# Dense part of a graph layer widened from 1536 to 1792 nodes

### What does this kernel compute?

```python
def sage_conv(x, src, dst, pW, pb, lW, lb, rW):
    msg = jax.nn.relu(x @ pW + pb)[src]
    agg = jax.ops.segment_sum(msg, dst, num_segments=N)
    deg = jax.ops.segment_sum(jnp.ones((src.shape[0],), msg.dtype), dst, num_segments=N)
    mean = agg / jnp.maximum(deg, 1.0)[:, None]
    out = mean @ lW + lb + x @ rW
    nrm = jnp.maximum(jnp.linalg.norm(out, axis=-1, keepdims=True), EPS_NORM)
    return out / nrm
```

### What does the change do?

The dense matrix gets 1792 columns, in passes of 256, 512, 512 and 512, so a layer has 196 dense steps in place of 147. The steps are dealt out by columns done and end with chunk 60. The gathered part begins at tile 219 in place of 187: 563 tiles and 71 chunks a layer. The matrix takes 229 cell writes in place of 197, of which 44 stand behind the last attention gather, in place of 32. Zeroing uses rows of 896 in place of 512 zeros, and the scratch for counting duplicates moves down by two blocks.

```diff
-DENSE = 1536
-HALF = 512
-PASSES = DENSE // HALF
+PASS_COLS = [256, 512, 512, 512]
+PASSES = len(PASS_COLS)
+PASS_AT = [sum(PASS_COLS[:part]) for part in range(PASSES)]
+DENSE, HALF = sum(PASS_COLS), max(PASS_COLS)
 DENSE_BLOCKS = DENSE // P
-PASS_BLOCKS = HALF // P
...
-COUNT_ROOT = 36
-ZEROS = 512
+COUNT_ROOT = 34
+ZEROS = 896
...
-ZERO_FROM, BUILD_FROM, LATE_CELLS = 1, 60, 32
+ZERO_FROM, BUILD_FROM, LATE_CELLS = 1, 60, 44
...
-DENSE_LAST = 64
+DENSE_LAST = 60
+
+def part_of(col):
+    return max(part for part in range(PASSES) if PASS_AT[part] <= col)
+
+def cols_done(d):
+    part, some = divmod(d, BLOCKS)
+    return PASS_AT[part] * BLOCKS + some * PASS_COLS[part] if part < PASSES else DENSE * BLOCKS
 
 def steps_done(q):
-    if q >= DENSE_LAST:
-        return STEPS
-    return DENSE_EARLY + (STEPS - DENSE_EARLY) * (q + 1) // DENSE_LAST
+    early = cols_done(DENSE_EARLY)
+    cols = min(DENSE * BLOCKS, early + (DENSE * BLOCKS - early) * (q + 1) // DENSE_LAST)
+    return max(d for d in range(STEPS + 1) if cols_done(d) <= cols)
...
-                sp.dma_start(m.a_rows[:, k, :], m.adj[j * P:(j + 1) * P, half * HALF:(half + 1) * HALF]).then_inc(s[f"stream{k}"], 16)
+                sp.dma_start(m.a_rows[:, k, 0:PASS_COLS[part]],
+                             m.adj[j * P:(j + 1) * P, PASS_AT[part]:PASS_AT[part] + PASS_COLS[part]]).then_inc(s[f"stream{k}"], 16)
...
-                    last = nc.tensor.matmul(m.ps[:, 2 + half, :], m.m_rows[:, k, half * P:(half + 1) * P], m.a_rows[:, k, :],
+                    last = nc.tensor.matmul(m.ps[:, 2 + half, 0:cols], m.m_rows[:, k, half * P:(half + 1) * P], m.a_rows[:, k, 0:cols],
```

More of the change, by code:

```diff
@@ L1026, in node_slots @@
         q = min(q for q in range(WORK) if steps_done(q) >= (part + 1) * BLOCKS) + 2
-        for n in range(part * PASS_BLOCKS, (part + 1) * PASS_BLOCKS):
+        for n in range(PASS_AT[part] // P, (PASS_AT[part] + PASS_COLS[part]) // P):
             while q in taken:
@@ L1154, in stream @@
                 u = w.step0 + d
-                k, j, half = u % STREAM, d % BLOCKS, d // BLOCKS
+                k, j, part = u % STREAM, d % BLOCKS, d // BLOCKS
                 sp.wait_ge(s["streamed"].sem, s["streamed"].free(u))
-                sp.dma_start(m.a_rows[:, k, :], m.adj[j * P:(j + 1) * P, half * HALF:(half + 1) * HALF]).then_inc(s[f"stream{k}"], 16)
+                sp.dma_start(m.a_rows[:, k, 0:PASS_COLS[part]],
+                             m.adj[j * P:(j + 1) * P, PASS_AT[part]:PASS_AT[part] + PASS_COLS[part]]).then_inc(s[f"stream{k}"], 16)
                 sp.dma_start(m.m_rows[:, k, :], block_rows(m.tables[w.l], j)).then_inc(s[f"stream{k}"], 16)
@@ L1206, in sweep_step @@
                 u = w.step0 + d
-                k, j = u % STREAM, d % BLOCKS
+                k, j, cols = u % STREAM, d % BLOCKS, PASS_COLS[d // BLOCKS]
                 pe.wait_ge(s[f"stream{k}"], 32 * (u // STREAM + 1))
@@ L1240, in combine @@
                 if w.dense(i):
-                    pe.wait_ge(s["turned"].sem, s["turned"].done(w.pass0 + n // PASS_BLOCKS))
-                    at = n % PASS_BLOCKS * P
+                    pe.wait_ge(s["turned"].sem, s["turned"].done(w.pass0 + part_of(n * P)))
+                    at = n * P - PASS_AT[part_of(n * P)]
                     sides = [m.agg_t[:, k, at:at + P] for k in range(2)]
@@ L1474, in turn @@
                 act.wait_ge(s["streamed"].sem, s["streamed"].done(w.step0 + (part + 1) * BLOCKS - 1))
-                used = w.slot0 + (ORDER.index(part * PASS_BLOCKS - 1) if part else ORDER.index(DENSE_BLOCKS - 1) - BLOCKS)
+                used = w.slot0 + (ORDER.index(PASS_AT[part] // P - 1) if part else ORDER.index(DENSE_BLOCKS - 1) - BLOCKS)
                 if used >= 0:
                     act.wait_ge(s["lmm"].sem, s["lmm"].done(used))
+                cols = PASS_COLS[part]
                 for k in range(2):
-                    last = nc.scalar.activation(m.agg_t[:, k, :], m.ps[:, 2 + k, :], ACT.Copy)
+                    last = nc.scalar.activation(m.agg_t[:, k, 0:cols], m.ps[:, 2 + k, 0:cols], ACT.Copy)
                 last.then_inc(s["turned"].sem, 1)
@@ L1883, in _ @@
                 for n in at_step(c, 4):
-                    if n == BLOCKS - ZEROS // D:
+                    if n == BLOCKS - -(-ZEROS // D):
                         dve.wait_ge(s["zeroed"], 16 * BLOCKS)
```

### What did one profiled run look like?

The page is one execution under the profiler, slowest core; times in us unless marked ns, Lnnn a source line. Parts: engine busy times, 40 slices in busy tenths (PEclk is TensorE's granted clock), DMA queues, the critical chain, the costliest instruction groups (busy, mean ns, idle before and its releaser), DMA issues. The chain is left out here.

```text
span 4383.0 us, 42516 instructions
## 1 busy us (share of the span) xinstructions
PE 3067.8 (70%) x12268; PEld 1730.8 (39%) x12268; DVE 1563.8 (36%) x5471; ACT 1022.4 (23%) x2518; POOL 2672.0 (61%) x2800
## 2 busy tenths in 40 slices
PE   7378888767777754777887657778777656666664
PEld 4366667545555532333333323333333222222222
DVE  5166766434444432122222221232222312433434
ACT  4255555434443331011111110111111100000000
POOL 1466656666666644666666646666666466666663
PEclk9588888877777667888888788888997878888875
DMA  6477878544444414555555435555554345555652
GB/s 189 140 250 244 264 247 253 157 130 136 139 142 131 139 54 137 170 168 172 170 177 176 123 121 160 175 170 175 173 179 132 122 153 178 185 185 178 184 155 71
DMA packets 444986, 723.53 MB, mean 165 GB/s; under 512 B 115842, under 2 KB 272019, under 8 KB 444752
## 3 DMA queue, kind: packets, MB, share of 16 engines
q0 software_dynamic: 130480, 353.90, 28.4%
q1 hardware_dynamic: 313888, 366.87, 26.1%
q10 hardware_dynamic: 384, 0.00, 0.0%
HBM read 625.47 MB, written 95.00 MB: 164 GB/s over the span
## 5 line engine op out<-in xcount | busy, mean ns | idle before, releaser
L1147 POOL DMA_INDIRECT ring<-message_table,src_index x1785 | 1697.4, 951 | 1022.7 <-issue 501.9
L559 POOL DMA_INDIRECT ring<-attention_table,src_index x784 | 757.8, 967 | 489.5 <-issue 211.6
L1212 PE MATMUL ps<-ring,attention_work 128*128 128x512 f32 x1764 | 921.5, 660 | 62.7 <-ACT attention_work L1479 29.2
L1704 PE MATMUL ps<-ring,one_hot 128*128 128x265 f32 x1568 | 599.7, 494 | 149.0 <-issue 147.8
L1212 PEld LDWEIGHTS ps<-ring,attention_work 128*128 128x128 f32 x1764 | 359.4, 214 | 452.7 <-issue 418.4
L1282 PE MATMUL ps<-ring,attention_work 128*32 128x256 f32 x3570 | 407.3, 441 | 138.9 <-issue 133.0
L1437 ACT ACTIVATE ring<-ps 128x256 f32<-128x256 f32 (+1 forms) x225 | 86.2, 383 | 1611.3 <-DMA attention_work<-run_flags 1448.6
L1352 DVE TENSOR_TENSOR attention_work<-attention_work,ps 128x160 f32<-128x160 f32 (+2 forms) x261 | 73.4, 294 | 1013.8 <-DMA root<-in_x 860.8
L1704 PEld LDWEIGHTS ps<-ring,one_hot 128*128 128x128 f32 x1568 | 337.3, 238 | 228.7 <-issue 197.7
L1224 PE MATMUL ps<-attention_work,ring 128*128 128x144 f32 x900 | 209.8, 366 | 311.0 <-ACT ring L1437 158.5
L1250 PE MATMUL ps<-w_l,attention_work 128*128 128x256 f32 x588 | 187.9, 449 | 234.5 <-issue 127.6
(11 more groups left out here) (167 smaller groups left out, 3071.9 us busy)
## 6 DMA issues: line engine op xcount, KB each, us to landing
ring<-dense_adjacency SPq DMA_DIRECT2D x441, 256.0 KB
attention_work<-message_table SPq DMA_DIRECT2D x441, 128.0 KB
attention_work<-in_dst_edges SPq DMA_DIRECT2D x112, 448.0 KB
dense_adjacency<-root SPq DMA_DIRECT2D x49, 768.0 KB
ring<-message_table,src_index POOLq DMA_INDIRECT x1785
attention_sums<-sums_out SPq DMA_DIRECT2D x112, 132.5 KB
ring<-attention_table,src_index POOLq DMA_INDIRECT x784
message_table<-attention_work SPq DMA_DIRECT2D x98, 128.0 KB
```

Of the source, the lines that this page charges most:

```text
L559: pool.indirect_dma_start(m.ring[:, k, t, 0:cols], None, table, bass.IndirectOffsetOnAxis(ap=m.src[:, at:at + 1], axis=0)).then_inc(s[f"ro ...
L1147: pool.indirect_dma_start(m.quad_ring[:, k, j, :], None, m.tables[w.l], bass.IndirectOffsetOnAxis(ap=m.src[:, t:t + 1], axis=0)).then_inc( ...
L1212: last = nc.tensor.matmul(m.ps[:, 2 + half, :], m.m_rows[:, k, half * P:(half + 1) * P], m.a_rows[:, k, :], start=(j == 0), stop=(j == BLO ...
L1704: last = nc.tensor.matmul(m.ps[:, 6 + parity, 0:SUMC], m.one_hot[:, parity, t, :], m.ring[:, k, t, 0:SUMC], start=(t == 0), stop=(c == 0 a ...
```

### How long did it take before?

| | us |
|---|---|
| median of 3 runs | 4396.35 (4392.05 to 4418.06) |
| the profiled execution | 4385.32 |
| its span | 4383.0 |
| TensorE matmul busy | 3067.8 (70%) |
| GpSimd busy | 2672.0 (61%) |
| VectorE busy | 1563.8 (36%) |
| ScalarE busy | 1022.4 (23%) |

### What was predicted before the run?

The prediction took GpSimd's gather path to pace the layers, with TensorE partly idle. Its terms, -139 us gathers, +25 us streamed bytes and +42 us attention, gave -72 us, about 4325 us, range 4262 to 4405 us.

### Did it help?

The kernel now needs 1.5% less time.

| | before | after |
|---|---|---|
| median | 4401.36 us (4 runs) | 4329.47 us (4 runs) |
| the profiled execution, its span | 4385.32, 4383.0 us | 4331.38, 4328.1 us |
| first gather of the first layer | 1681.4 us | 1736.6 us |
| the three layers, from there to the end | 2701.7 us | 2591.5 us |

The ratio is 0.9847, with a 95% interval of 0.9816 to 0.9877. A second set of runs of the same kernel, on another chip, gave 0.9864 (0.9825 to 0.9903). Two parts add up to this: in the profiles the layers became 110 us shorter and all that comes before them 55 us longer.

A forecast was written before the change was run, and what follows sets the result against it.

The forecast's parts named there:

- 139 us gained on gathers: In the three layers: 32 tiles fewer in each, 96 x 1.45 us = 139 us off the gather path.
- 25 us lost to more streamed bytes: In the layers: more streamed bytes beside the gathers should cost some 20 to 30 us, an estimate, summed as 25 us.
- 42 us lost in the attention phase: Before the layers: 32 more cell writes, plus a few us for counting and zeroing, cost some 42 us in all.
- TensorE's added work falls into idle time: In the layers: about 0.9 us more per chunk on 8.6 busy us in 11.6, so most is hidden.
- The strongest rival: In the layers: TensorE holds the buffers, added products are paid almost in full, 4468 us; slower by over 1% had 0.13.
- 1.45 us per tile is the rate of the gather path: In the layers: gathered tiles set the pace at about 1.45 us each, while TensorE idles a quarter of the time or more.
- The given-back 25 us: In the layers: the loss put down to more streamed bytes beside the gathers, estimated at some 20 to 30 us.
- The added TensorE time: In the layers: 588 more records cost 195 to 260 us of TensorE, less 96 one-hot sums and 12 flips saved.
- The 12 more writes behind the last gather: End of the attention phase: twelve more cell writes move the last one from 1611 us by 15 us, delaying the layers.
- The 20 more between the gathers: In the attention phase: 20 more cell writes among gathers, where GpSimd already issues 68 transfers in 100 us, cost about 25 us.

### Why was the prediction right, and where its terms were off?

The prediction was 4325 us, in a range of 4262 to 4405 us, with 139 us gained on gathers, 25 us lost to more streamed bytes and 42 us lost in the attention phase. Measured were 4329.47 us after 4401.36 us, a ratio of 0.985 (0.982 to 0.988). That the median fell by just the 72 us of the sum is in part luck: the interval allows 54 to 81 us, and in the two profiled executions the layers became 110 us shorter and what comes before them 55 us longer.

**Main cause.** Each layer is paced by GpSimd, which sends the indirect gathers one behind the other, and the change takes 96 of them (12 chunks of 8) away. One gather costs 0.95 us and 0.30 us of issue. The layers went from 2701.7 to 2591.5 us in the profiles, 110 us less: GpSimd's gathers with their issue take 116 us less, and its waits between them 6 us more. With 86 gathers added to the changed kernel and nothing else touched it was 106 us slower again.

**"TensorE's added work falls into idle time": right in the main.** With 427 us of dense products taken out of the changed kernel the time fell by 37 us only, and with the added pass's products and loads left out (163 us of TensorE) by 17 us. The prediction had argued this from two layers that moved at one pace with 517 and 441 us of busy TensorE in 700 us.

**The strongest rival, that TensorE's work holds the buffers (4468 us), fell** with the same two runs. GpSimd does wait inside the layers, 386 us in all. With 427 us less work for TensorE in its dense products it still waited 340 us, and a gather took 1.444 us (1274 in 1840 us of the layers) against 1.469 us. The trace shows why: most of these waits are not for TensorE's work, but for word of it. Inside the layers GpSimd pauses for more than 0.7 us 137 times, nearly always behind 8 or 16 gathers, and 136 of these pauses end about 0.26 us behind an update of the semaphore (the counter by which engines signal each other) that tells of a chunk's sum. The sum had mostly ended long before. ScalarE, which copies each sum out, shows how late the word comes: it starts 0.07 us behind the end of a sum's last product where nothing holds it up, but 4.3 us in the median of the 213 sums (4.8 us in the kernel before), and then 0.02 us behind the update. Here is one such place in the kernel after. The sum that frees GpSimd's buffers is the first line and ends at 3107.26 us; ScalarE and GpSimd go on only at 3118 us. The labels behind their arrows name a transfer, but in the program the sum is all that GpSimd waits for there:

```profile
3106.62 0.64 PE L1294 MATMUL ps<-ring,attention_work 128*32 128x256 f32 x8
...
3110.75 0.59 PE L1224 MATMUL ps<-ring,attention_work 128*128 128x512 f32 x1 [0.72 <-issue]
3112.15 0.59 PE L1224 MATMUL ps<-ring,attention_work 128*128 128x512 f32 x1 [0.81 <-issue]
...
3114.07 0.95 POOL L1158 DMA_INDIRECT ring<-message_table,src_index  x1 [0.31 <-issue]
...
3117.99 0.38 ACT L1449 ACTIVATE ring<-ps 128x256 f32<-128x256 f32 x1 [8.59 <-DMA attention_work<-run_flags]
3118.22 0.95 POOL L1158 DMA_INDIRECT ring<-message_table,src_index  x1 [3.21 <-DMA attention_work<-run_flags]
```

TensorE itself crawls there too. Over all rows of 16 gathers without a pause in the kernel after (58 of them) it is busy for 94% of the first 10 us and for 37% of the last 4 us; with half of the dense products gone (73 rows), for 88% and 15%. This points to GpSimd bringing its own waits about: they come with long rows of its transfers, and so they can stay when TensorE has less to do. It is read from the traces and not shown by a run, as none spaced the gathers out to see whether the waits go.

**"1.45 us per tile is the rate of the gather path": the right sum from a coarser account.** Added alone, a gather costs 1.23 us, close to its own 1.25 us, not 1.45 us. The rest are the waits: 377 us over 225 chunks before, 1.68 us each. Had they gone with their chunks, 96 x 1.25 + 12 x 1.68 = 140 us would have been gained, the forecast's 139. They did not: 386 us over 213 chunks are 1.81 us each. For a change that takes gathers out of a chunk without taking the chunk, 1.45 us would be too much as well.

**The given-back 25 us: of the right size, cause not shown.** 139 us less the 110 us measured is 29 us, and all of it stands in these waits: 386 us, where 213 chunks at the old 1.68 us would have had 357. The forecast had put the 25 us down to more streamed bytes and named no row for it, and no run shows that term. TensorE's added work is as good a candidate: the run with half of its dense products left out kept every streamed byte and got 37 us back. The run without the added pass got back 17 us, too little to be told from nothing.

**The added TensorE time was sized too large.** The forecast had 195 to 260 us for 588 records, from half to two thirds of the 660 ns that a 512-column record lasts. A 256-column record lasts 447 ns, even more than two thirds, but the records overlap: before, 1764 of them at 660 ns filled 921.5 us, 0.52 us each. Half of that is what was found, 159 us more for 588, 0.27 us each. As this term lay off the path, the miss cost little.

**The attention phase was sized a little too small: 42 us forecast, 55 us between the two profiles.** The 12 more writes behind the last gather cost 15.4 us, as forecast. The 20 more between the gathers cost 30.5 us, 1.52 us each, not 25 us. With these 32 columns of cells left unwritten the changed kernel took 46 us less. The last 10.5 us stand ahead of the first cell write; this is not shown to be the change's, as six further profiles of kernels with the changed zeroing and counting have the first write anywhere from 792 to 805 us, against 812.6 us after and 802.1 us before.

**What the prediction did not see.** It took the write burst as a plain addition and was right in the sum, but not in the reason. The engines still had some 50 to 60 us of attention work left when the burst began, which could have run beside it. During the burst they nearly stood still: TensorE was busy for 4.94 of 58 us. With GpSimd made to wait for a chunk's sum ahead of every six or seven writes, the same work took 42 to 47 us less. Why an unbroken row of indirect transfers holds the others up is not settled. The DMA engines were busy for 2% of that stretch, so it is not their bandwidth.

**What a gather's record covers.** The Trainium skill says on its page "Perfetto Trace Analysis", in the section "DMA Instruction — SWDGE (GPSIMD)", that the profiler ends such a record when the last descriptor is written, not when the data has moved. By it the 0.95 us of a gather tells of GpSimd's writing of descriptors and not of how long the rows take to arrive. The runs agree in that the mean record stayed at 948 to 954 ns as the streams and products around it changed, and that the time moved with the number of records.

### What carries over to other kernels?

Ask of an engine with 60% busy time whether it is in fact sending without a break: issue time and busy time together made GpSimd the pace-setter here (1.25 of 1.45 us), while TensorE, busy for 70% of the span, had room for 159 us more. Two stages of one kernel that run at the same pace with different work on the busiest engine show this before anything is changed. And look for stretches in which a side task runs alone: cut into groups behind a wait on the main work, 44 transfers that had cost their full length ran beside it. When a wait seems to hang on another engine's work, compare the end of that work with the end of the wait: here the word of a finished sum came some 4 us late in the median, and 427 us less work for the other engine took 46 us off 386 us of waits.

### What did the hardware show that was not expected?

While GpSimd sends indirect transfers without a pause, the other engines slow down to a crawl after some 10 to 20 us, although the DMA engines are nearly idle in the burst of cell writes. TensorE's recorded products then start at distances near multiples of 0.70 us (1.4, 2.1, 2.8 us), where the same products stand 0.24 us apart else. The granted clock in the burst was 0.50, the lower of TensorE's two levels (1.2 GHz), behind work at 0.96 in the 10 us before; half a clock cannot explain distances ten times as long. In the middle of a layer the same crawl stands at full clock (1.00, 2.4 GHz). This is the windows view of the place shown above, the first 10 us at full pace and then 4 us of the crawl:

```profile
3100.00:3110.00 10.00, 10.00 (x41) 4.58 (x40) 2.51 (x12) 1.02 (x3) 7.82 (x8) 1.00 0.74 232
...
3112.00:3116.00 4.00, 0.97 (x2) 0.21 (x2) 0.00 (x0) 0.00 (x0) 2.40 (x3) 1.00 0.67 209
```

The start of a layer looks alike, with 48 gathers in a row before GpSimd first pauses. This is TensorE's timeline there in the changed kernel, and GpSimd's first pause:

```profile
1769.05 0.58 PE L1294 MATMUL ps<-ring,attention_work 128*32 128x256 f32 x1 [2.16 <-issue]
1771.15 0.58 PE L1294 MATMUL ps<-ring,attention_work 128*32 128x256 f32 x1 [1.52 <-issue]
1773.95 0.58 PE L1294 MATMUL ps<-ring,attention_work 128*32 128x256 f32 x1 [2.22 <-issue]
...
1804.05 7.76 PE L1224 MATMUL ps<-ring,attention_work 128*128 128x256 f32 x24 [0.82 <-issue]
...
1811.74 0.64 PE L1294 MATMUL ps<-ring,attention_work 128*32 128x256 f32 x8
```

```profile
1804.67 0.94 POOL L1158 DMA_INDIRECT ring<-message_table,src_index  x1 [8.23 <-PE ps L1294]
```

GpSimd pauses from 1796.4 to 1804.7 us, and TensorE is back at its pace at 1804.05 us, late in that pause: the crawl outlasted the sending by more than 7 us. Behind it eight such products fit into 0.64 us. What the other engines wait for in a crawl no run here shows.
